# Expert lists built in four column groups, and expert rows scattered straight onto the first layer norm's rows

## The chip, the cores and the metric

One core of a Trainium2 chip runs the whole program in one launch. The metric is the device time of that launch in microseconds (us), as the median of several runs. TensorE is called PE, VectorE DVE, ScalarE ACT, GpSimd POOL and SyncE SP.

## The reference, cut to what matters

The input is x, 16384 tokens of 256 float32. It goes through a selective-scan layer (8 sequences of 2048), a residual and a layer norm, then through a mixture of 16 experts, a residual and a second layer norm. The expert part is:

```
xn      = x / rms(x) * norm_weight
logits  = xn @ router_weight.T + router_bias ;  probs = softmax(logits)
idx     = the 1024 tokens with the largest logit, for each expert
y       = fc2(gelu(fc1(xn[idx])))              # 256 -> 1024 -> 256, own weights per expert
gates   = probs of that expert at idx
output[idx] += y * gates ;  gate_sums[idx] += gates
output  = output / gate_sums where gate_sums > 0, else 0
result  = layernorm(x + output)
```

A token may be chosen by several experts or by none.

## The kernel before, in words

Three phases follow each other, each in a block of its own with a program per engine and semaphores between them.

**Scan phase** (`mamba_phase`). 32 chunks of 512 tokens, 16 states each; an order written out by hand (`PE_AT`, `ACT_AT`, `DVE_AT`, `POOL_AT`) says at which state every other piece of work is placed. It leaves in DRAM the first layer norm's rows `x1`, the rows `table` (x1 scaled by its rms, and 16 probabilities, 272 floats a token) and the router logits. SP's program stores and loads per chunk; one of its DMAs, `zero_acc`, writes zeros over the chunk's rows of `acc` (257 floats a token).

**Expert phase** (`experts_phase`). A first block finds by bisection, for each expert, which tokens are taken, and gives each taken token its slot 0 to 1023, cut in a low part (`slot_lo`, 0 to 127) and a high part (`slot_hi`, 1 to 8; 0 for a token not taken). Its last PE work transposes these (line 1172). The second block runs the experts one after the other, two by two in buffers:

- DVE, `make_hots`: `hot_lo[p, i, ck]` is 1 where token (p, ck) has low slot i (128 by 128 elements a partition, line 1366); `hot_hi` the same for the high part (line 1363), and `where` (lines 1370, 1371) is `hot_hi` times the token's partition and block number, 16 columns for each of 128 blocks ck.
- PE, `make_list` (line 1255): 128 matmuls, one for each ck, with `hot_lo[:, :, ck]` (128 columns) as weights and 16 columns of `where` as moving data, sum into `list_ps` [128, 16]. DVE, `make_idx` (lines 1378, 1380), turns this into the 1024 row numbers.
- POOL, `gather` (line 1425): 8 indirect DMAs fetch rows of `table`. PE, `turn` (line 1267), transposes them, ACT, `copy_turn` (line 1319), copies them out. PE, `fc1` (line 1280), ACT, `gelu` (line 1329), PE, `fc2` (line 1292), DVE, `add_bias` (line 1398), ACT, `times_gate` (line 1339) into `give`, whose 257th column is the gate itself (line 1390).
- POOL, `scatter` (line 1435): 8 indirect DMAs add rows of `give` (257 floats) onto `acc`. The scatter of one expert waits for the landing of that of the expert before.

PE's order is: list and turn of expert 0; then for each expert fc1(e), list(e+1), fc2(e), turn(e+1). DVE's is: gates(e), hots(e+1), idx(e+1), the four bias additions of e. POOL's is: gather(e+1), scatter(e).

**Final phase** (`final_phase`). 32 chunks in four buffers. SP loads `acc` and `x1` (lines 1499, 1500); DVE turns the gate sum into a reciprocal (lines 1515 to 1519), adds acc times it to x1 (line 1522), takes the statistics (1526, 1530, 1533); POOL the root (1560), DVE the shift (1539), ACT the output (1573), and ACT stores it (1577). A buffer is loaded again once ACT has read it.

Of the kernel before, what the change touches and what calls it, by code (L numbers as in the profile page):

```python
# [7 lines left out]
P = 128  # L8
# [71 lines left out]
def mamba_phase(nc, d):  # L80
# [33 lines left out]
    with ExitStack() as ctx:  # L114
# [72 lines left out]
        zeroed, waited, pool_waited, sp_waited = sem("zeroed"), sem("waited"), sem("pool_waited"), sem("sp_waited")  # L187
# [61 lines left out]
        def _(sp):  # L249
# [10 lines left out]
            def zero_acc(c):  # L260
                sp.dma_start(chunk_rows(d["acc"], c),
                             zeros[:].unsqueeze(1).to_broadcast([P, Q, D + 1])).then_inc(zeroed, 16)

# [38 lines left out]
            def body(c, j):  # L302
                par = j % 2
                f = c + 1
                z_made.wait_ge(sp, c)
                sp.sem_inc(sp_waited, 1)
                load_xT(c + 2, par)
                load_xk(c)
                store_b(f, 1 - par)
                load_b(c, par, 2)  # L310
                zero_acc(c)
# [7 lines left out]
            zero_acc(final)  # L319
# [3 lines left out]
            sp.wait_ge(zeroed, 16 * (NCH + 1))  # L323
# [677 lines left out]
def experts_phase(nc, d):  # L1001
# [20 lines left out]
    with ExitStack() as ctx:  # L1022
# [11 lines left out]
        ident_h = sb("ident_h", [P, P], BF16)  # L1034


        with ExitStack() as ctx2:
# [139 lines left out]
        iota_lo = sb("iota_lo", [P, P, J], BF16)  # L1177
# [11 lines left out]
        where_f = sb("where_f", [P, KT])  # L1189
        idx = sb("idx", [P, 2, KT], I32)  # L1190
# [5 lines left out]
        give = sb("give", [P, 2, KT, D + 1])  # L1196
        list_ps = ctx.enter_context(nc.psum_tensor("list_ps", [P, CH], F32))[:, 0:2 * KT]
# [5 lines left out]
            sem("gates_made"))  # L1203
        turned, turn_copied, fc1_made, gelu_made, fc2_made, bias_added, given, added, waited = (
            sem("turned"), sem("turn_copied"), sem("fc1_made"), sem("gelu_made"), sem("fc2_made"),
            sem("bias_added"), sem("given"), sem("added"), sem("waited"))
        PAIRS = -(-KT // 2)
        TURNS = HALVES * KD
# [16 lines left out]
        NC2 = 5  # L1225
        with nc.Block() as block:
            @block.sync
            def _(sp):
# [4 lines left out]
                for dst, src in ((iota_lo, "iota_lo"), (iota_hi, "iota_hi"), (block_no, "block_no"),  # L1233
                                 (part_no, "part_no"), (nw_k, "nw_col")):
# [13 lines left out]
            def _(pe):  # L1248
                def make_list(e):

                    wait(pe, hots, (e + 1) * 4)
                    if e.per or e.base:
                        wait(pe, idx_ops, e * 2)
                    for ck in range(NCK):
# [3 lines left out]
                    mm.then_inc(list_made, 1)  # L1258

                def turn(e, par):  # L1260
                    wait(pe, gathered, (e + 1) * (16 * KT))
                    for n in range(TURNS):
# [21 lines left out]
                def fc2(e, par):  # L1284
                    for q in range(KT):
# [10 lines left out]

                first = Count(None, 0, 0)
                make_list(first)
                turn(first, 0)

                def body(e, par, last):
# [3 lines left out]
                    fc2(e, par)  # L1305
                    if not last:
                        turn(e + 1, 1 - par)
# [4 lines left out]
            def _(act):  # L1312
                def copy_turn(e, par):
                    if e.per or e.base > 1:
                        wait(act, fc1_made, (e + -1) * (HALVES * FT))
                    for n in range(TURNS):
# [15 lines left out]
                def times_gate(e, par):  # L1332
                    wait(act, gates_made, (e + 1) * 1)
                    if e.per or e.base > 1:
                        wait(act, added, (e + -1) * (16 * KT))
                    for n in range(PAIRS):
# [8 lines left out]
                copy_turn(first, 0)  # L1345

                def body(e, par, last):
                    gelu(e, par)
                    times_gate(e, par)
                    if not last:  # L1350
                        copy_turn(e + 1, 1 - par)
# [4 lines left out]
            def _(dve):  # L1356
                def make_hots(e):

                    if e.per or e.base:
                        wait(dve, list_made, e * 1)  # L1360
# [5 lines left out]
                    dve.tensor_tensor(hot_lo[:], lo.unsqueeze(1).to_broadcast([P, P, NB, J]),  # L1366
                                      iota_lo[:].unsqueeze(2).to_broadcast([P, P, NB, J]),
# [4 lines left out]
                                      ALU.mult).then_inc(hots, 1)  # L1372

# [8 lines left out]

                def copy_gates(e, par):
                    wait(dve, gathered, (e + 1) * (16 * KT))
                    if e.per or e.base > 1:
                        wait(dve, added, (e + -1) * (16 * KT))
# [5 lines left out]
                def add_bias(e, par):  # L1392
                    if e.per or e.base:
                        wait(dve, given, e * PAIRS)
                    for n in range(PAIRS):
# [5 lines left out]

                dve.wait_ge(ex_in, 16 * NC2)
                first = Count(None, 0, 0)
                make_hots(first)
                make_idx(first, 0)

                def body(e, par, last):
                    copy_gates(e, par)
                    if not last:
                        make_hots(e + 1)  # L1410
# [249 lines left out]
```

## Time and profile before

| | |
|---|---|
| median of 3 runs | 5610.65 us (5607.6 to 5620.83) |
| the profiled execution's own time | 5598.56 us |
| its span | 5596.8 us |
| busy share of the span | PE 89%, DVE 69%, ACT 62%, POOL 64% |
| mean granted TensorE clock | 0.915 |
| DMA | 355.80 MB, 64 GB/s over the span |

A busy share is a mean over phases with different limits, so the profile is read phase by phase. A busy PE is not a PE at its peak: spans of matmuls overlap, and the pace is read from the distance between starts. `PEclk` is the granted clock, 1.0 for 2.4 GHz and 0.5 for 1.2 GHz.

### The profile page before, as it was taken

What the parts mean: (1) busy time and instruction counts of PE and PEld (TensorE: products, weight loads), DVE (VectorE), ACT (ScalarE), POOL (GpSimd) and SP (SyncE); (2) the same over time, 40 slices, a digit from 0 to 9 for tenths busy, and PEclk for the clock granted to TensorE, in tenths of its full rate; (3) what the DMA queues carried; (4) which work ended last, traced back from release to release, by engine and by line L of the source; (5) the groups of instructions that cost most, each with busy time, mean ns of one, the idle gap of its engine ahead of it and who ended that gap; (6) DMA issues with size and microseconds to landing.
All of it is one profiled execution on the core that took longest, in us unless ns stands there. A gap on an engine that the chain in (4) does not pass through costs nothing. (4 is left out here: it accounts for less than half of the span.)

```text
span 5596.8 us, 73711 instructions
## 1 busy us (share of the span) xinstructions
PE 4967.8 (89%) x22137; PEld 3181.5 (57%) x22137; DVE 3839.6 (69%) x5162; ACT 3468.2 (62%) x5546; POOL 3592.8 (64%) x1266
## 2 busy tenths in 40 slices
PE   6999999999999999999999999999239999999960
PEld 3555555555555555555555555555127777777740
DVE  2898889888888988888888988898551111111117
ACT  3788888888887888877778887788002222222224
POOL 3788888788877888877888877887003333323321
PEclk8999999999999999999999999999558889888885
DMA  1111122111221111221112211112012222222239
GB/s 56 51 58 58 53 69 65 59 56 53 62 74 52 56 59 58 66 62 58 50 58 62 68 56 59 51 57 66 24 42 56 47 60 58 61 52 53 55 85 299
DMA packets 186495, 355.80 MB, mean 64 GB/s; under 512 B 17028, under 2 KB 155844, under 8 KB 165236
## 3 DMA queue, kind: packets, MB, share of 16 engines
q1 hardware_dynamic: 144628, 299.66, 16.9%
q0 software_dynamic: 24576, 34.68, 4.1%
q10 hardware_dynamic: 16896, 16.78, 0.9%
q8 instruction: 176, 2.88, 0.2%
q14 instruction: 219, 1.79, 0.1%
HBM read 262.23 MB, written 88.84 MB: 63 GB/s over the span
## 5 line engine op out<-in xcount | busy, mean ns | idle before, releaser
L939 POOL TENSOR_TENSOR sb_h<-sb_dtu,sb_b_row 128x2048 f32<-128x2048 f32 x512 | 2318.4, 4542 | 546.9 <-PE hT_ps L430 541.9
L812 DVE TENSOR_TENSOR_SCAN sb_h<-da_ps,sb_state,sb_h 128x512 f32<-128x512 f32 x1536 | 1909.4, 1272 | 121.1 <-ACT da_ps L645 101.8
L645 ACT ACTIVATE da_ps<-sb_dt,sb_a_neg 128x512 f32<-128x512 f32 x2050 | 1391.7, 688 | 171.3 <-DVE sb_h L812 150.5
L430 PEld LDWEIGHTS hT_ps<-sb_ident,sb_h 128*128 128x128 f32 x8208 | 993.8, 143 | 809.9 <-issue 465.7
L430 PE MATMUL hT_ps<-sb_ident,sb_h 128*128 128x128 f32 x8208 | 1199.6, 279 | 119.2 <-ACT sb_chT L655 94.0
L436 PE MATMUL sum_ps<-sb_chT,sb_ident 128*128 128x512 f32 x2052 | 1124.3, 633 | 7.9 <-ACT sb_chT L655 7.4
L655 ACT ACTIVATE sb_chT<-hT_ps,sb_cT 128x512 f32<-128x512 f32 x1026 | 703.1, 685 | 377.9 <-PE hT_ps L430 372.8
L828 DVE SCALAR_TENSOR_TENSOR sb_yT<-hT_ps,sb_cT,sb_yT 128x512 f32<-128x512 f32 x1026 | 752.7, 734 | 123.9 <-PE hT_ps L430 119.8
L812 DVE TENSOR_TENSOR_SCAN sb_h<-da_ps,sb_h 128x512 f32<-128x512 f32 x512 | 607.5, 1212 | 171.4 <-POOL sb_h L939 101.9
L1435 POOL DMA_INDIRECT rows_acc<-sb_give,sb_idx x128 | 305.4, 2386 | 396.8 <-ACT sb_give L1339 320.1
L1425 POOL DMA_INDIRECT sb_rows<-rows_table,sb_idx x128 | 122.7, 958 | 661.7 <-DVE sb_idx L1380 475.6
L367 PE MATMUL f_ps<-sb_u,sb_conv_d 128*128 128x512 f32 x1088 | 536.0, 593 | 0.0
L436 PEld LDWEIGHTS sum_ps<-sb_chT,sb_ident 128*128 128x128 f32 x2052 | 337.5, 198 | 328.2 <-ACT sb_chT L655 223.5
L1292 PE MATMUL o_ps<-sb_w,sb_hT 128*128 128x256 f32 x2048 | 479.2, 399 | 0.0
L1339 ACT ACTIVATE sb_give<-sb_yb,sb_gates 128x256 f32<-128x256 f32 x128 | 58.1, 501 | 660.1 <-DVE sb_yb L1398 660.1
L1292 PEld LDWEIGHTS o_ps<-sb_w,sb_hT 128*128 128x128 f32 x2048 | 412.8, 202 | 62.1 <-issue 0.5
L1280 PE MATMUL h_ps<-sb_xeT,sb_w 128*128 128x512 f32 x1024 | 442.6, 593 | 0.2
L1378 DVE COPY sb_where_f<-list_ps 128x8 f32<-128x8 f32 x16 | 2.7, 167 | 578.8 <-PE list_ps L1255 578.8
L1329 ACT ACTIVATE sb_hT<-h_ps,sb_b 128x512 f32<-128x512 f32 x256 | 209.4, 818 | 263.7 <-PE h_ps L1280 263.7
L1398 DVE TENSOR_TENSOR sb_yb<-o_ps,sb_b 128x512 f32<-128x512 f32 x64 | 44.3, 692 | 467.6 <-PE o_ps L1292 467.6
L1280 PEld LDWEIGHTS h_ps<-sb_xeT,sb_w 128*128 128x128 f32 x1024 | 193.3, 190 | 238.6 <-issue 238.3
L1255 PEld LDWEIGHTS list_ps<-sb_where,sb_hot_lo 128*128 128x128 bf16 x2048 | 281.3, 306 | 22.7 <-DVE sb_where L1371 15.7
(154 smaller groups left out, 5756.3 us busy)
## 6 DMA issues: line engine op xcount, KB each, us to landing
sb_b_row<-b_rows SPq DMA_DIRECT2D x130, 1024.0 KB, 5.4
sb_w<-in_W SPq DMA_DIRECT2D x32, 1024.0 KB, 6.4
rows_table<-sb_row SPq DMA_DIRECT2D x33, 544.0 KB
sb_xT<-in_xT SPq DMA_DIRECT2D x34, 512.0 KB, 4.2
rows_acc<-sb_zeros SPq DMA_DIRECT2D x33, 514.0 KB, 7.3
sb_xk<-in_x SPq DMA_DIRECT2D x33, 512.0 KB, 4.0
rows_x<-sb_xk SPq DMA_DIRECT2D x33, 512.0 KB
sb_acc_f<-rows_acc SPq DMA_DIRECT2D x32, 514.0 KB, 6.1
```

Of the source, the lines that this page charges most:

```text
L367: mm = pe.matmul(front("conv", m), conv_d[:, m, k, :], u[:, m, k:k + CH], start=k == 0, stop=k == TAPS - 1, skip_group_check=True)
L430: t = pe.transpose(hT_ps[:, 0 if q in ON_ACT else 1, m * P:(m + 1) * P], h[:, slot, m, q * P:(q + 1) * P], ident[:])
L436: pe.matmul(sum_ps[:, q - 2, :], ident[:], chT[:, q - 2, :], start=False, stop=last, skip_group_check=True).then_inc(summed.sem, 1)
L645: act.activation(da_ps[:, m % 2, :], dt[:, slot, m, :], ACT.Exp, scale=a_neg[:, m, n:n + 1]).then_inc(decayed.sem, 1)
L655: act.activation(chT[:, q - 2, :], hT_ps[:, 0, :], ACT.Copy, scale=cT[:, slot, q, n:n + 1]).then_inc(scaled.sem, 1)
L812: dve.tensor_tensor_scan(h[:, n % 4, m, :], da_ps[:, m % 2, :], h[:, n % 4, m, :], before, ALU.mult, ALU.add).then_inc(scanned.sem, 1)
L828: dve.scalar_tensor_tensor(yT[:, slot, q, :], hT_ps[:, 1, :], cT[:, slot, q, n:n + 1], yT[:, slot, q, :], ALU.mult, ALU.add).then_inc(adde ...
L939: pool.tensor_tensor(h[:, n % 4], dtu[:, slot], b_row[:, n // GN % 2, n % GN, :].unsqueeze(1).to_broadcast([P, M, CH]), ALU.mult).then_inc ...
L1255: mm = pe.matmul(list_ps, hot_lo[:].rearrange("p i b j -> p i (b j)")[:, :, ck], where[:].rearrange("p a i b j -> p (a i) (b j)")[:, :, ck ...
L1280: mm = pe.matmul(h_ps[:, n % 2, 0:HW], w1[:, par, k, f * P:(f + 1) * P], xeT[:, par, k, hf * HW:(hf + 1) * HW], start=k == 0, stop=k == KD ...
L1292: mm = pe.matmul(o_ps[:, n % 2, q % 2, :], hT[:, f, q * P:(q + 1) * P], w2[:, par, f, :], start=f == 0, stop=f == FT - 1)
L1435: pool.indirect_dma_start(out=d["acc"], out_offset=bass.IndirectOffsetOnAxis(ap=idx[:, par, q:q + 1], axis=0), in_=give[:, par, q, :], in_ ...
```

## The change

The scan phase no longer writes zeros to `acc`; there is no `acc`. The probabilities of all tokens are loaded into SBUF during the bisection. Once the first list is made, DVE sums for each token the probabilities of the experts that took it and inverts the sum (`sum_gates`); this goes through a transpose, an ACT copy and two SP stores into a DRAM table `inv`, one float a token. For each expert POOL fetches, after its rows, the inverses of its tokens (`gather_inv`, 8 more indirect DMAs), and the gate becomes probability times inverse. So `give` has 256 columns, and the scatter adds onto `x1` itself. The final phase loads `x1` alone and begins with the statistics.

The list: `hot_lo` is laid out the other way round (block outside, slot inside). The matmul for block ck has the 16 columns of `where` as weights and `hot_lo`'s 128 columns as moving data, and writes 16 partitions at 32 * (ck mod 4) of `quarter_ps`. DVE copies this out and one matmul with `fold` adds the four groups into `list_ps`. The orders change: PE runs fc1(e), list(e+1), fc2 of q 0 and 1, the fold, fc2 of q 2 to 5, half of turn(e+1), fc2 of q 6 and 7, the other half. ACT and DVE are cut accordingly.

```diff
-            def zero_acc(c):
-                sp.dma_start(chunk_rows(d["acc"], c), ...
+                    sp.dma_start(probs[:], d["table"][CH:, D:].rearrange("(b p) e -> p b e", p=P)).then_inc(probs_in, 16)
...
-        hot_lo = sb("hot_lo", [P, P, NB, J], BF16)
+        hot_lo = sb("hot_lo", [P, NB, J, P], BF16)
...
+                sp.wait_ge(inv_copied, 1)
+                sp.dma_start(d["inv"].rearrange("(b p) o -> b (p o)", p=P)[Q:, :], inv_rows[:]).then_inc(inv_stored, 16)
+                sp.dma_start(d["inv"].rearrange("(b p) o -> b (p o)", p=P)[:Q, :], inv_rows[0:Q, :]).then_inc(inv_stored, 16)
...
+                    for ck in range(NCK):
+                        g = ck % GROUPS
+                        mm = pe.matmul(quarter_ps[32 * g:32 * g + 2 * KT, :],
+                                       where[:].rearrange("p a i b j -> p (a i) (b j)")[:, :, ck],
+                                       hot_lo[:].rearrange("p b j i -> p (b j) i")[:, ck, :],
+                                       start=ck < GROUPS, stop=ck >= NCK - GROUPS)
+                        if ck >= NCK - GROUPS:
+                            mm.then_inc(quarters_made, 1)
+                def fold_list(e):
+                    wait(pe, quarters_copied, (e + 1) * 1)
...
-                        mm = pe.matmul(list_ps, hot_lo[:].rearrange("p i b j -> p i (b j)")[:, :, ck],
-                                       where[:].rearrange("p a i b j -> p (a i) (b j)")[:, :, ck],
-                                       start=ck == 0, stop=ck == NCK - 1)
+                    pe.matmul(list_ps, quarter[:], fold[:], start=True, stop=True).then_inc(list_made, 1)
...
                     fc1(e, par)
                     if not last:
                         make_list(e + 1)
-                    fc2(e, par)
+                    fc2(e, par, range(0, 2))
                     if not last:
-                        turn(e + 1, 1 - par)
+                        fold_list(e + 1)
+                    fc2(e, par, range(2, KT - 2))
+                    if not last:
+                        turn(e + 1, 1 - par, range(0, TURNS // 2))
+                    fc2(e, par, range(KT - 2, KT))
+                    if not last:
+                        turn(e + 1, 1 - par, range(TURNS // 2, TURNS))
...
-                    dve.tensor_tensor(hot_lo[:], lo.unsqueeze(1).to_broadcast([P, P, NB, J]),
-                                      iota_lo[:].unsqueeze(2).to_broadcast([P, P, NB, J]),
+                    dve.tensor_tensor(hot_lo[:], lo.unsqueeze(3).to_broadcast([P, NB, J, P]),
+                                      iota_lo[:].unsqueeze(1).unsqueeze(1).to_broadcast([P, NB, J, P]),
                                       ALU.is_equal).then_inc(hots, 1)
...
+                def sum_gates():
+                    dve.wait_ge(probs_in, 16)
+                    dve.scalar_tensor_tensor(taken[:], slot_hi[:].rearrange("p b (e j) -> p j b e", e=E), 0.0,
+                                             probs[:].rearrange("p (j b) e -> p j b e", j=J), ALU.is_gt,
+                                             ALU.mult).then_inc(inv_ops, 1)
...
+                    wait(dve, inv_gathered, (e + 1) * (16 * KT))
                     col = rows[:, par].rearrange("p k d -> p d k")[:, D:, :][:, e.value(), :]
-                    dve.tensor_copy(gates[:, par, :], col)
-                    dve.tensor_copy(give[:, par, :, D], col).then_inc(gates_made, 1)
+                    dve.tensor_tensor(gates[:, par, :], col, inv_own[:, par, :], ALU.mult).then_inc(gates_made, 1)
...
+                def gather_inv(e, par):
+                    for q in range(KT):
+                        pool.indirect_dma_start(
+                            out=inv_own[:, par, q:q + 1], out_offset=None, in_=d["inv"],
...
-                            out=d["acc"], out_offset=bass.IndirectOffsetOnAxis(ap=idx[:, par, q:q + 1], axis=0),
+                            out=d["x1"], out_offset=bass.IndirectOffsetOnAxis(ap=idx[:, par, q:q + 1], axis=0),
...
-                    sp.dma_start(acc[:, r], rows_of(d["acc"], c + 1)).then_inc(loaded[r], 16)
                     sp.dma_start(x1[:, r], rows_of(d["x1"], c + 1)).then_inc(loaded[r], 16)
...
-                        dve.scalar_tensor_tensor(x1[:, r, q, :], acc[:, r, q, 0:D], gate_r[:, r, q:q + 1],
-                                                 x1[:, r, q, :], ALU.mult, ALU.add).then_inc(combined, 1)
```

## Rows read from the trace of the kernel before

**Rows 1.** Windows by phase: start:end, length, busy us of each engine, clock, DMA share, GB/s

```profile
0.00:3950.00 3950.00, 3714.00 (x16661) 2246.88 (x16661) 3362.26 (x4211) 3094.05 (x4969) 3132.50 (x978) 0.96 0.19 59
...
4128.00:4173.00 45.00, 21.35 (x145) 20.79 (x146) 14.40 (x10) 2.02 (x3) 7.85 (x8) 0.50 0.33 122
4173.00:5426.00 1253.00, 1208.95 (x5232) 893.67 (x5230) 201.99 (x184) 305.79 (x447) 420.18 (x248) 0.89 0.24 52
5426.00:5596.80 170.80, 0.00 (x0) 0.00 (x0) 131.73 (x545) 66.36 (x128) 32.29 (x32) 0.50 0.92 295
```

**Rows 2.** Timeline of one expert: start, length, engine, line, operation [idle before <-releaser]

```profile
4200.28 17.47 PE L1255 MATMUL list_ps<-sb_where,sb_hot_lo 128*128 128x16 bf16 x128
...
4217.60 29.25 PE L1292 MATMUL o_ps<-sb_w,sb_hT 128*128 128x256 f32 x128
4217.79 0.17 DVE L1378 COPY sb_where_f<-list_ps 128x8 f32<-128x8 f32 x1 [38.12 <-PE list_ps L1255]
...
4218.97 0.94 POOL L1425 DMA_INDIRECT sb_rows<-rows_table,sb_idx  x1 [51.61 <-DVE sb_idx L1380]
...
4227.69 0.94 POOL L1425 DMA_INDIRECT sb_rows<-rows_table,sb_idx  x1 [0.30 <-issue]
...
4246.89 0.69 DVE L1398 TENSOR_TENSOR sb_yb<-o_ps,sb_b 128x512 f32<-128x512 f32 x1 [6.21 <-PE o_ps L1292]
...
4248.25 8.69 DVE L1366 TENSOR_TENSOR sb_hot_lo<-sb_slot_lo,sb_iota_lo 128x16384 bf16<-128x16384 bf16 x1
...
4249.15 0.42 PEld L1267 LDWEIGHTS turn_ps<-sb_ident,sb_rows 128*128 128x128 f32 x4 [1.66 <-ACT sb_xeT L1319]
...
4249.40 9.03 POOL L1435 DMA_INDIRECT rows_acc<-sb_give,sb_idx  x1 [20.76 <-ACT sb_give L1339]
...
4250.22 12.18 PE L1280 MATMUL h_ps<-sb_xeT,sb_w 128*128 128x512 f32 x28
```

**Rows 3.** Line 1378, once per expert: ns min/median/max, first and last start

```profile
L1378 DVE COPY sb_where_f<-list_ps x16: 165/167/168, 4156.0 to 5314.8; 128x8 f32<-128x8 f32 x16
```

**Rows 4.** Windows of 10 us at the list's start, columns as in Rows 1

```profile
4200.00:4210.00 10.00, 10.00 (x75) 9.78 (x73) 0.00 (x0) 3.22 (x1) 0.00 (x0) 0.67 0.00 0
4210.00:4220.00 10.00, 10.00 (x64) 9.55 (x64) 0.33 (x2) 0.00 (x0) 0.94 (x1) 0.50 0.01 2
```

**Rows 5.** Timeline: the bf16 transposes at clock 0.5, and two matmuls with fresh weights

```profile
4119.20 3.71 PE L1172 MATMUL cut_ps<-sb_ident_h,sb_part_h 128*128 128x128 bf16 x32 [24.50 <-DVE sb_part_h L1145]
...
3962.02 0.50 PEld L1159 LDWEIGHTS cnt_ps<-sb_counts,sb_same 128*128 128x128 f32 x2 [17.26 <-DVE sb_above L1080]
```

**Rows 6.** Groups of the expert phase, shapes apart: xcount | busy us, mean ns | idle before

```profile
L1398 DVE TENSOR_TENSOR sb_yb<-o_ps,sb_b 128x512 f32<-128x512 f32 x64 | 44.3, 692 | 467.6 <-PE o_ps L1292 467.6
...
L1363 DVE TENSOR_TENSOR sb_hot_hi<-sb_slot_hi,sb_iota_hi 128x1024 bf16<-128x1024 bf16 x15 | 10.3, 688 | 0.0
```

**Rows 7.** Line 1435, the scatter: ns min/median/max, first and last start

```profile
L1435 POOL DMA_INDIRECT rows_acc<-sb_give,sb_idx x128: 1551/1557/9257, 4249.4 to 5419.0; - x128
```

**Rows 8.** Timeline of the first expert: its list

```profile
4138.38 17.59 PE L1255 MATMUL list_ps<-sb_where,sb_hot_lo 128*128 128x16 bf16 x128 [15.47 <-DVE sb_where L1371]
```

**Rows 9.** Final phase: one window of 25 us, and two groups of line and operation

```profile
5525.00:5550.00 25.00, 0.00 (x0) 0.00 (x0) 20.17 (x83) 11.11 (x22) 5.35 (x6) 0.50 1.01 318
...
L1573 ACT ACTIVATE sb_out_f<-sb_x_f,sb_shift_f,sb_rstd_f 128x256 f32<-128x256 f32 x128 | 66.4, 589 | 121.7 <-DVE sb_shift_f L1539 115.7 <-ACT sb_out_f L1573 6.0
L1522 DVE SCALAR_TENSOR_TENSOR sb_x_f<-sb_acc_f,sb_gate_r,sb_x_f 128x256 f32<-128x256 f32 x128 | 53.5, 480 | 1.1
```

**Rows 10.** DMA issues: queue, count, KB each, median us from issue to landing

```profile
rows_acc<-sb_zeros SPq DMA_DIRECT2D x33, 514.0 KB, 7.3
...
sb_rows<-rows_table,sb_idx POOLq DMA_INDIRECT x128, 2.8
rows_acc<-sb_give,sb_idx POOLq DMA_INDIRECT x128, 3.9
b_rows<-sb_rest SPq DMA_DIRECT2D x33, 32.0 KB, 1.6
```

More of the change, by code:

```diff
@@ L1189, in experts_phase @@
         where_f = sb("where_f", [P, KT])
+        quarter = sb("quarter", [P, P])
+        fold = sb("fold", [P, 2 * KT])
         idx = sb("idx", [P, 2, KT], I32)
@@ L1282, in fc1, with fc2 @@
                             mm.then_inc(fc1_made, 1)
-                def fc2(e, par):
-                    for q in range(KT):
+                def fc2(e, par, qs):
+                    for q in qs:
                         if q % HT == 0:
@@ L1297, in _ @@
                 first = Count(None, 0, 0)
+                pe.wait_ge(ex_in, 16 * NC2)
+                pe.wait_ge(cleared, 1)
                 make_list(first)
-                turn(first, 0)
+                fold_list(first)
+                turn(first, 0, range(TURNS))
+                pe.wait_ge(inv_ops, 4)
+                pe.transpose(inv_ps, inv[:], ident[:]).then_inc(inv_turned, 1)
                 def body(e, par, last):
@@ L1312, in _, with copy_turn @@
             def _(act):
-                def copy_turn(e, par):
-                    if e.per or e.base > 1:
+                def copy_turn(e, par, turns):
+                    if turns[0] == 0 and (e.per or e.base > 1):
                         wait(act, fc1_made, (e + -1) * (HALVES * FT))
-                    for n in range(TURNS):
+                    for n in turns:
                         hf, k = divmod(n, KD)
@@ L1330, in gelu, with times_gate @@
                                            bias=b1[:, par, f:f + 1]).then_inc(gelu_made, 1)
[L1332 to L1336, printed above, removed]
+                def times_gate(e, par, pairs):
+                    if pairs[0] == 0:
+                        wait(act, gates_made, (e + 1) * 1)
+                        if e.per or e.base > 1:
+                            wait(act, added, (e + -1) * (16 * KT))
+                    for n in pairs:
                         wait(act, bias_added, e * PAIRS + (n + 1))
@@ L1344, in _ @@
                 act.wait_ge(ex_in, 16 * NC2)
-                copy_turn(first, 0)
+                copy_turn(first, 0, range(TURNS))
+                act.wait_ge(inv_turned, 1)
+                act.activation(inv_rows[:], inv_ps, ACT.Copy).then_inc(inv_copied, 1)
                 def body(e, par, last):
                     gelu(e, par)
-                    times_gate(e, par)
+                    times_gate(e, par, range(0, PAIRS - 1))
                     if not last:
-                        copy_turn(e + 1, 1 - par)
+                        copy_turn(e + 1, 1 - par, range(0, TURNS // 2))
+                    times_gate(e, par, range(PAIRS - 1, PAIRS))
+                    if not last:
+                        copy_turn(e + 1, 1 - par, range(TURNS // 2, TURNS))
                 experts(act, body)
@@ L1404, in _ @@
                 make_hots(first)
+                copy_quarters(first)
                 make_idx(first, 0)
+                sum_gates()
                 def body(e, par, last):
@@ L1410, in body @@
                         make_hots(e + 1)
+                        copy_quarters(e + 1)
+                    add_bias(e, par, range(0, 1))
+                    if not last:
                         make_idx(e + 1, 1 - par)
-                    add_bias(e, par)
+                    add_bias(e, par, range(1, PAIRS))
                 experts(dve, body)
@@ L1621, in host_layout @@
     bf = lambda v, shape: np.ascontiguousarray(np.broadcast_to(v, shape)).astype(half)
-    a["iota_lo"] = bf(np.arange(P)[None, :, None], (P, P, J))
+    a["iota_lo"] = bf(np.arange(P)[None, :], (P, P))
+    fold = np.zeros((4, 32, 2 * KT), np.float32)
+    fold[:, :2 * KT] = np.eye(2 * KT, dtype=np.float32)
+    a["fold"] = fold.reshape(P, 2 * KT)
     a["iota_hi"] = bf(np.arange(1, KT + 1)[None, :, None], (P, KT, J))
@@ L1633, in build @@
 def build(nc, d, T, D, E):
-    for name, width in (("x1", D), ("table", D + E), ("acc", D + 1)):
+    for name, width in (("x1", D), ("table", D + E), ("inv", 1)):
         d[name] = nc.dram_tensor("rows_" + name, (T + CH, width), F32, kind="Internal").ap()
```

89 lines of the change are left out of this document (54 added, 35 removed).

## The prediction

> **What bounds the kernel now.** I read the windows by phase first [rows 1], because a mean busy share hides the limits. The scan phase takes 3950 us with PE busy for 94% of it and the DMA engines for 19%. The experts take 1253 us behind a start of 45 us, with PE busy for 96% at a mean clock of 0.89. The final phase takes 171 us with no PE work, at a DMA share of 0.92. Two phases with two limits are thus open to this change: PE's order of work in the one, bytes in the other.
>
> Then the timeline of one expert [rows 2]. PE goes through fc1, list, fc2 and turn with hardly a gap, so every us taken from one of them is a us of the period. The period is (5314.8 - 4217.8) / 14 = 78.36 us, from the copy after the second list to the one after the sixteenth [rows 2, 3]. Its parts: the list, from its first start to the copy, 17.5 us. Fc2 at full clock is four pairs, one bias addition apart: 0.69 + 6.21 = 6.90 us, so 27.6 us. The turn lasts from the end of fc2 (just before the last bias addition, 4246.7) to fc1's first matmul (4250.2), 3.5 us, of which 1.66 is a wait for ACT in the middle. Fc1 is 2 x 8 x 2 products, each two instructions in float32: 64 matmuls, and 28 of them took 12.18 us with a tail of 0.6, so 0.43 each and 27.5 us. These make 76.1; the missing 2.2 us is fc2 at half clock (here its 128 matmuls took 29.25 us, tail included). The clock windows [rows 4] show why: the granted clock is 0.67 in the list's first 10 us and 0.50 in the next, that is 2.4 GHz for some 3.4 us and then 1.2, and PE had done nothing but list matmuls for those 3.4 us when it fell. The list went at 75 matmuls in the window with the fall, 0.133 us each, and at 0.137 over all: its pace isn't set by the array's clock.
>
> **The change part by part.**
>
> *The list.* 128 matmuls remain, but with 16 columns of weights and 128 contiguous moving columns. The nearest row for 128 moving bf16 columns is the transposes of line 1172 [rows 5]: 32 in 3.71 us, with the last one's tail some 0.106 us apart, at 1.2 GHz. At 2.4 GHz that is 0.053 us, if nothing overlaps and weights hide beside the matmul before, as 16 columns should. Bounds: from below 0.013 us (four groups wholly at once), from above 0.25 us (weights and matmul one after the other, as the two of line 1159 [rows 5]). I take 0.053: 6.8 us for the list, against 17.5. PE then streams without pause, so I take the clock to stay at 1.0, and fc2 gets its 2.2 us back. The fold adds one matmul, about 0.3 us; DVE's copy of [128, 128] before it is hidden by fc2 of q 0 and 1, 6.9 us.
>
> *The turn.* Four groups of transposes at 0.42 to 0.45 us [rows 2] stay, 1.75 us; the wait for ACT goes, because fc2 of q 6 and 7 lies in the middle. What is late next is the gather. From the fold: the first bias addition 0.7 and the index operations with their copy 0.5, POOL's first issue 0.8 after them (4217.79 to 4218.97 less the two operations), the last issue 8.7 after that (4218.97 to 4227.69), landing 2.8 [rows 10]: 13.5 us. PE reaches the turn after 4 q of fc2 and the fold, 14.1 us. It fits, by half a us.
>
> So the period becomes 27.5 + 6.8 + 27.6 + 1.8 + 0.3 = 64.0 us, 14.4 less, 15 times: **-216 us**.
>
> *The second gather.* Eight more issues, bounded by 1.25 us each (as the first gather's) and by 1.86 (as the scatter's, 1.56 + 0.30); a 4-byte row should be no dearer than a 1088-byte one, so 1.25. The inverses are there 10 us after the rows, at 23.5 us after the fold; fc1 starts at 22.7. `copy_gates` waits for them on DVE, and behind it is queued `make_hots`, for which the next list waits at 50.2.
>
> *hot_lo.* 16384 elements took 8.69 us [rows 2]. Now the slot value is read in place 128 times where 8 neighbours were read in turn. The bound from below is the same 8.7 us; the bound from above is the pace at which DVE takes one element where it took two: 1024 bf16 elements and 512 float32 ones both take 0.69 us [rows 6], so twice as long, 17.4 us. I take 17.4, since DVE no longer gets neighbouring elements from one operand. In the Trainium skill, Vector Engine (DVE) Microarchitecture Reference, section 5.1, one element read again and again as a source of a two-source 2-byte operation ran at one result a cycle; by that rule the trace's 8.69 us would double as well. Hots then end at about 43 us after the fold, 7 us ahead of the list's start: hidden, except at the start.
>
> *POOL behind hot_lo.* The first scatter of an expert, issued while hot_lo ran, took 9.03 us instead of 1.56 and ended 1.5 us after hot_lo did [rows 2]; the maximum over all is 9.26 [rows 7]. So with 17.4 us it is held till 43.2, seven more at 1.86 follow, and the last lands 3.9 us after issue [rows 10]: 58.6. The next index operations wait for that, at 64.8. It hides with 6 us to spare.
>
> *The start.* Before the first list hot_lo costs 8.7 us more. That list runs at clock 0.5, 13.6 us against 17.6 [rows 8]: -4.0; fold and copy +0.8. Then a chain that was not there: after the turn, PE's transpose and ACT's copies 1.2, a store 0.5 + 1.6 as that of b_rows [rows 10], POOL 0.5, eight gathers and landing 11.6, gates and hots 19.8: 35.2 us, against 27.5 of fc1. Stall 7.7 us. Together **+13 us**. If hot_lo stays fast, -3.
>
> *The final phase.* In its middle the DMA share is 1.01 at 318 GB/s [rows 9]. A chunk moves 514 + 512 + 512 KB, 1.575 MB, 4.95 us; 32 of these are 158 us of the 171. Without acc it is 1.049 MB, 3.3 us at the same rate, 106 us: **-53 us**. DVE loses 53.5 us of line 1522 [rows 9]; ACT's 66 us with its 32 issues comes to under 85. Bounds: if the round through a buffer limits, about 4 us a chunk, -30; if only the 1028-byte rows were slow, -63.
>
> *The scan phase.* 33 zero writes go [rows 10]. At a DMA share of 0.19 [rows 1] no engine waits for these bytes: 0. If SP's queue mattered, a few us.
>
> Sum against the profiled execution's own 5598.6: -216 + 13 - 53 = -256, 5342.6. It lies 12 us below the median of the runs shown, so the forecast is **5355**. A measurement here tells 0.3%, 17 us, from no change.
>
> **The rivals.**
>
> *The four groups overlap in full.* Then the list is 1.7 us, the period 58.9; -292 for the experts, +3 at the start, -53: about 5269. Against it: two instructions a block must still be issued. The Trainium skill, TensorEngine Tiling (Array Packing), section Theoretical Speedup, gives up to 4 times for 32 columns or fewer. No row here shows two matmuls side by side.
>
> *The clock falls in the list all the same.* It fell 3.4 us into the old one. Then 64 matmuls run at 0.053 and 64 at 0.106, 10.2 us, and fc2 keeps its 2.2 us: period 69.6, -131 + 13 - 53: 5440. It counts if the chip takes 16 columns of weights for little work.
>
> *POOL becomes the bound.* The loop from fold over both gathers, hots, held scatter to landing is 58.6 us at 1.25 us an inverse gather, and each 0.1 more costs 0.8. It binds past 2.0 us. At 2.75 the period is 69.8, -129 + 13 - 53: 5442. For it: POOL is held by DVE already. Against: the first gather's even 1.25 us.
>
> *Slower: weights and matmul don't overlap in column groups.* The place is make_list. At 0.25 us each [rows 5] it takes 32 us: +12.9 us of period with the other gains, 15 times +194, the start +32, final -53: 5784. It turns slower than before once a block takes over 0.166 us. Against: every stream in the trace hides its weights, the old list's 128 strided columns too.
>
> *The change doesn't do what it says:* hot_lo's price falls on each expert. It needs hots to end later than 50 us after the fold, 7 us later than reckoned; then it is the POOL case.
>
> **How the numbers follow.** Forecast 0.50; full overlap 0.17; clock 0.13; POOL 0.12; slower 0.06; none of these, about as before, 0.02. The range of 5275 to 5460 takes in the forecast, most of the full overlap and the next two. Faster 0.92, same 0.02, slower 0.06.
>
> **What would show it.** A period of 64 us between the copies to `where_f`; list matmuls 0.053 us apart; PEclk at 1.0 through the list; hot_lo at 17.4 us; the first scatter of each expert at some 18 us; fc1 right behind the turn; final phase 118 us at a DMA share near 1. Wrong if the list takes over 10 us, or if DVE's hots end at fc1's end.

## The result and the profile after

The changed kernel takes 5281.28 us (median, 5277.26 to 5289.02), and the kernel before beside it on the same chip 5614.27. The ratio is 0.9404 (0.9389 to 0.9419). The profiled execution took 5277.26 us, its span 5275.5, against 5598.56 and 5596.8 before.

The windows by phase answer to [rows 1], with the same columns. Their bounds are the marks of this trace: end of the scan phase, first `hot_lo`, first fc1 matmul, first instruction of the final phase.

```profile
0.00:3964.00 3964.00, 3723.22 (x16661) 2249.20 (x16661) 3361.73 (x4211) 3094.91 (x4969) 3131.86 (x978) 0.96 0.17 54
...
4142.00:4184.50 42.50, 8.02 (x147) 7.21 (x148) 25.98 (x11) 2.06 (x3) 10.35 (x8) 0.54 0.35 128
4184.50:5162.90 978.40, 948.91 (x5264) 643.98 (x5262) 337.01 (x186) 277.61 (x447) 669.01 (x376) 0.99 0.31 67
5162.90:5275.50 112.60, 0.00 (x0) 0.00 (x0) 65.74 (x320) 66.34 (x128) 32.25 (x32) 0.50 0.91 298
```

With the same marks in both traces, the scan phase is 13.4 us longer (3964.1 against 3950.7), the way from the first `hot_lo` to the first fc1 1.6 shorter (42.6 against 44.2), the experts 274.9 shorter (978.3 against 1253.2) and the final phase 58.1 shorter (112.6 against 170.7): 321.2 in all, and with 0.1 of the bisection the 321.3 between the spans. The mean clock of the expert phase rose from 0.89 to 0.99.

The timeline of one expert answers to [rows 2]. The last row is the next expert's copy to `where_f`.

```profile
4288.32 0.29 PE L1283 MATMUL list_ps<-sb_fold,sb_quarter 128*128 128x16 f32 x2
...
4288.46 14.06 PE L1318 MATMUL o_ps<-sb_w,sb_hT 128*128 128x256 f32 x64
...
4290.46 1.02 POOL L1493 DMA_INDIRECT sb_rows<-rows_table,sb_idx  x1 [5.96 <-DVE sb_idx L1429]
...
4299.31 0.95 POOL L1493 DMA_INDIRECT sb_rows<-rows_table,sb_idx  x1 [0.30 <-issue]
...
4302.36 1.04 PE L1293 MATMUL turn_ps<-sb_ident,sb_rows 128*128 128x128 f32 x8
...
4309.30 0.94 POOL L1502 DMA_INDIRECT sb_inv_own<-rows_inv,sb_idx  x1 [0.30 <-issue]
...
4311.01 27.63 PE L1306 MATMUL h_ps<-sb_xeT,sb_w 128*128 128x512 f32 x64
...
4311.82 0.17 DVE L1452 TENSOR_TENSOR sb_gates<-sb_rows,sb_inv_own 128x8 f32<-128x8 f32 x1 [0.78 <-DMA sb_inv_own<-rows_inv,sb_idx]
...
4312.67 17.22 DVE L1409 TENSOR_TENSOR sb_hot_lo<-sb_slot_lo,sb_iota_lo 128x16384 bf16<-128x16384 bf16 x1
4312.80 18.59 POOL L1512 DMA_INDIRECT rows_x<-sb_give,sb_idx  x1 [2.56 <-issue]
...
4338.58 2.23 PE L1271 MATMUL quarter_ps<-sb_hot_lo,sb_where 128*16 128x128 bf16 x128
...
4342.89 1.56 POOL L1512 DMA_INDIRECT rows_x<-sb_give,sb_idx  x1 [0.30 <-issue]
...
4348.56 0.16 DVE L1427 COPY sb_where_f<-list_ps 128x8 f32<-128x8 f32 x1
```

The list takes 2.23 us where it took 17.5, and PE passes from fc2 to the turn, from there to fc1 and on to the list without a gap. The group of the copies gives the period and answers to [rows 3].

```profile
L1427 DVE COPY sb_where_f<-list_ps x16: 154/155/167, 4164.9 to 5062.0; 128x8 f32<-128x8 f32 x16
```

The second copy starts at 4229.82, so the period is (5062.0 - 4229.8) / 14 = 59.44 us. The windows of 10 us around the list, in place of [rows 4], show the clock at 1.00 throughout.

```profile
4332.00:4342.00 10.00, 10.00 (x150) 5.87 (x149) 0.29 (x1) 3.84 (x5) 8.47 (x6) 1.00 0.66 73
4342.00:4352.00 10.00, 10.00 (x49) 8.86 (x48) 0.93 (x3) 0.91 (x2) 3.88 (x4) 1.00 0.31 41
```

The start has a row that the prediction did not have. Here is its timeline, up to the second list.

```profile
4141.93 17.22 DVE L1409 TENSOR_TENSOR sb_hot_lo<-sb_slot_lo,sb_iota_lo 128x16384 bf16<-128x16384 bf16 x1
...
4160.29 3.65 PE L1271 MATMUL quarter_ps<-sb_hot_lo,sb_where 128*16 128x128 bf16 x128 [24.02 <-DVE sb_where L1414]
...
4165.17 3.77 DVE L1435 SCALAR_TENSOR_TENSOR sb_taken<-sb_slot_hi,sb_probs 128x2048 f32<-128x2048 bf16 x1
4166.26 3.71 POOL L1493 DMA_INDIRECT sb_rows<-rows_table,sb_idx  x1 [218.78 <-DVE sb_idx L1429]
...
4198.89 0.17 DVE L1452 TENSOR_TENSOR sb_gates<-sb_rows,sb_inv_own 128x8 f32<-128x8 f32 x1 [26.32 <-DMA sb_inv_own<-rows_inv,sb_idx]
...
4217.85 3.65 PE L1271 MATMUL quarter_ps<-sb_hot_lo,sb_where 128*16 128x128 bf16 x128 [5.41 <-DVE sb_where L1414]
```

`taken`, the first operation of `sum_gates`, reads two operands from SBUF, and POOL's first gather is held beside it: 3.71 us instead of the 1.20 that the first gather of the kernel before took. The second list waits 5.41 us for DVE, because DVE's gates waited for the first inverses, and it then runs in 3.65 us like the first one. The windows of the two lists show both at half clock.

```profile
4160.00:4164.00 4.00, 3.65 (x128) 3.40 (x128) 0.14 (x1) 0.00 (x0) 0.00 (x0) 0.50 0.01 4
4217.80:4221.50 3.70, 3.65 (x129) 3.45 (x129) 0.00 (x0) 0.00 (x0) 0.00 (x0) 0.50 0.02 4
```

Of the final phase, one window and the wait of its first operation, in place of [rows 9]:

```profile
5200.00:5225.00 25.00, 0.00 (x0) 0.00 (x0) 15.67 (x78) 15.50 (x31) 7.38 (x8) 0.50 1.01 331
```

```profile
DVE sb_stats_f L1591 <- DMA sb_x_f<-rows_x: 25.6, 28, 3.8
```

The DMA engines are full, now at 331 GB/s, and DVE waits 28 times for the load.

### The profile page after: what moved, and what is told of

It is laid out like the page before. It is cut to its first block and busy times, and to the rows that moved or that the text cites. A ratio compares the mean times of both kernels' runs of the same rounds, so it can differ in the third digit from the quotient of the medians.

```text
span 5275.5 us, 73356 instructions
## 1 busy us (share of the span) xinstructions
PE 4703.6 (89%) x22170; PEld 2920.5 (55%) x22170; DVE 3920.5 (74%) x4943; ACT 3440.9 (65%) x5547; POOL 3843.5 (73%) x1394
## 5 line engine op out<-in xcount | busy, mean ns | idle before, releaser
L429 PE MATMUL sum_ps<-sb_chT,sb_ident 128*128 128x512 f32 x2052 | 1138.6, 641 | 8.6 <-ACT sb_chT L648 8.1
L1512 POOL DMA_INDIRECT rows_x<-sb_give,sb_idx x128 | 433.4, 3386 | 113.6 <-ACT sb_give L1377 74.3
L1318 PE MATMUL o_ps<-sb_w,sb_hT 128*128 128x256 f32 x2048 | 452.6, 381 | 0.0
L1318 PEld LDWEIGHTS o_ps<-sb_w,sb_hT 128*128 128x128 f32 x2048 | 387.0, 191 | 51.5 <-issue 0.7
L1366 ACT ACTIVATE sb_hT<-h_ps,sb_b 128x512 f32<-128x512 f32 x256 | 184.5, 721 | 245.9 <-PE h_ps L1306 245.9
L1409 DVE TENSOR_TENSOR sb_hot_lo<-sb_slot_lo,sb_iota_lo 128x16384 bf16<-128x16384 bf16 x16 | 275.6, 17223 | 0.0
L352 PE MATMUL f_ps<-sb_xT,sb_w_in 128*128 128x512 f32 x544 | 260.0, 603 | 16.4 <-DVE sb_d_diag L877 16.4
```

What stands on the lines that cost most here:

```text
L429: pe.matmul(sum_ps[:, q - 2, :], ident[:], chT[:, q - 2, :], start=False, stop=last, skip_group_check=True).then_inc(summed.sem, 1)
L1318: mm = pe.matmul(o_ps[:, n % 2, q % 2, :], hT[:, f, q * P:(q + 1) * P], w2[:, par, f, :], start=f == 0, stop=f == FT - 1)
L1409: dve.tensor_tensor(hot_lo[:], lo.unsqueeze(3).to_broadcast([P, NB, J, P]), iota_lo[:].unsqueeze(1).unsqueeze(1).to_broadcast([P, NB, J, P ...
L1512: pool.indirect_dma_start(out=d["x1"], out_offset=bass.IndirectOffsetOnAxis(ap=idx[:, par, q:q + 1], axis=0), in_=give[:, par, q, :], in_o ...
```

## The experiments

The first question was why the list takes a third of the forecast: whether four column groups overlap, or something else made the 16-column matmuls fast. The second was how the two halves of the change add up, and what the third edit, the turn cut in two, is worth. A difference of one profile's scan phase is left out of all readings; why, the last runs of this section say.

**One column group.** All 128 matmuls write the first group and accumulate there.

```diff
-                        g = ck % GROUPS
+                        g = 0
-                                       start=ck < GROUPS, stop=ck >= NCK - GROUPS)
+                                       start=ck == 0, stop=ck == NCK - 1)
```

> Every block of the list writes the same 16 partitions, so all 128 matmuls go to one column group; the rest is the changed kernel. Theory (in the changed kernel four matmuls run side by side, each in its own column group): the list goes from 2.2 us to 128 x 0.053 = 6.8 us at full clock and from 3.65 to 13.6 us for the first one at half clock, period from 59.4 to 64.0 us, total 5281 + 15 x 4.6 + 10 = 5360 us. Rival (16 columns of weights make the matmul short by themselves, the groups overlap nothing): the list stays at 2.2 us and the total at 5281. Second question: if the granted clock falls within this longer list, the period is about 3 us longer still, some 5410.

5363.08 us, ratio 0.9549 (0.9533 to 0.9565). Period 64.58. Two lists of its timeline, one period apart:

```profile
4344.84 7.33 PE L1271 MATMUL quarter_ps<-sb_hot_lo,sb_where 128*16 128x128 bf16 x128
...
4409.37 7.33 PE L1271 MATMUL quarter_ps<-sb_hot_lo,sb_where 128*16 128x128 bf16 x128
```

With one group the prediction's own sum comes out: 6.8 us forecast, 7.33 measured; a matmul follows the one before after (7.33 - 0.22) / 127 = 0.056 us (0.22 is one matmul's own duration). The rest of the fall, from 7.3 to 2.2 us, is due to the groups. The edit changes two things at once: which columns of the array a matmul uses, and whether it accumulates onto the same 16 partitions of PSUM as the one before. No run separates them. The clock stays at 1.00 in this longer list as well:

```profile
4345.00:4352.00 7.00, 7.00 (x128) 7.00 (x126) 0.00 (x0) 0.64 (x1) 4.82 (x4) 1.00 0.64 67
```

**Two column groups,** to see whether the gain goes by the number of groups.

```diff
-                        g = ck % GROUPS
+                        g = ck % 2
-                                       start=ck < GROUPS, stop=ck >= NCK - GROUPS)
+                                       start=ck < 2, stop=ck >= NCK - 2)
```

> The kernel after, but the 128 matmuls of the list alternate between two column groups instead of four. Theory (groups run side by side, and within one group a matmul follows the one before it after 55 ns, as the run with one group showed): two matmuls per 55 ns, 3.5 us for a list at full clock and some 3.8 with its tail, period 59.45 + 1.5 = 61.0 us, experts 24 us longer than after, some 5305. Rival 1 (what makes four groups fast is that something other than the group is free, so that two groups already reach the 16 to 17 ns pace): list 2.2 us, period 59.45, 5281. Rival 2 (only all four together overlap): list 7.3 us, period 64.6, 5363.

5305.65 us (5300.29 to 5312.67), ratio 0.945 (0.9435 to 0.9465), period 61.02. Its list:

```profile
4341.82 3.77 PE L1271 MATMUL quarter_ps<-sb_hot_lo,sb_where 128*16 128x128 bf16 x128
...
4402.84 3.77 PE L1271 MATMUL quarter_ps<-sb_hot_lo,sb_where 128*16 128x128 bf16 x128
```

The theory's list, period and total were met. Per matmul the distances are 0.056, (3.77 - 0.22) / 127 = 0.028 and (2.2 - 0.22) / 127 = 0.0156 us for one, two and four groups: 2.0 and 3.6 times the pace.

**The list alone,** and **the scatter alone.** The first is the changed kernel with `acc`, its zeros and the old gates; the second has the old list on the new scatter. The heart of each edit, against the changed kernel:

```diff
--- the list alone
+            def zero_acc(c):
+                sp.dma_start(chunk_rows(d["acc"], c),
+                             zeros[:].unsqueeze(1).to_broadcast([P, Q, D + 1])).then_inc(zeroed, 16)
-        give = sb("give", [P, 2, KT, D])
+        give = sb("give", [P, 2, KT, D + 1])
...
--- the scatter alone
-        hot_lo = sb("hot_lo", [P, NB, J, P], BF16)
+        hot_lo = sb("hot_lo", [P, P, NB, J], BF16)
-                        mm = pe.matmul(quarter_ps[32 * g:32 * g + 2 * KT, :],
+                        mm = pe.matmul(list_ps, hot_lo[:].rearrange("p i b j -> p i (b j)")[:, :, ck],
...
```

> The kernel before with the list in four groups, the other hot_lo layout and the new orders alone; acc, its zeros and the old final phase stay. If the two parts of the change don't touch each other: period 59.4 us against 78.4, 15 x 19 = -285, start +9 for hot_lo and -14 for the first list, no stall before the second list, final phase 171 us: 5614 - 290 = 5324. Rival (the gain needs the scatter part too, or the parts hinder each other through POOL): period off 59.4 by over 1 us.

> The changed kernel with the old list, old hot_lo layout and old orders. The second gather hides: period stays at 78.4 us, final phase 113 us against 171, no zeros: 5614 - 58 = 5556. Rival (the second gather or the held scatter costs time of its own with the old order): period over 79 us, total over 5570. Rival (the zero writes cost time in the scan phase): total under 5545.

The list alone: 5323.73 us, ratio 0.9481 (0.9465 to 0.9497), period 59.32, final phase 169.1. The scatter alone: 5562.26, 0.9902 (0.9885 to 0.9918), period 78.41, final phase 113.2. Against 5619.17 of the kernel before beside them that is -295.4 and -56.9, which would put the whole change at 5266.8. It takes 5281, 14 more, but each of these ratios is known to about 9 us only, so the medians alone don't show that the parts are in each other's way.

The traces do, once the scan phase is left out. From the first `hot_lo` to the end it is 1468.1 us before, 1176.7 with the list alone (-291.4), 1416.1 with the scatter alone (-52.0) and 1133.5 with both (-334.6): 8.8 us are lost where the two meet. In the list alone the second list follows fc1 at once in 2.12 us. In the changed kernel there are the stall of 5.4, 1.5 us for the cold second list and 15 x 0.12 us of period, 8.7 in all. The 2.5 us of the held first gather are not among them: the scatter alone has them too (3.71 us, against 1.20 in the list alone). The scatter alone has no stall, since its `hot_lo` takes 8.68 us.

**The turn in one piece.** All of turn(e+1) after the last of fc2.

```diff
-                    fc2(e, par, range(2, KT - 2))
+                    fc2(e, par, range(2, KT))
-                        turn(e + 1, 1 - par, range(0, TURNS // 2))
-                    fc2(e, par, range(KT - 2, KT))
-                    if not last:
-                        turn(e + 1, 1 - par, range(TURNS // 2, TURNS))
+                        turn(e + 1, 1 - par, range(TURNS))
```

> The changed kernel with the turn in one piece behind fc2, as before. Theory (the cut hides the wait for ACT in the middle of the turn): 1.8 us of idle PE come back for each of 15 experts, 5281 + 27 = 5308, and the gather has 7 us more to land. Rival (the cut is worth nothing, since gelu or the gather ends last anyway): 5281.

5309.95 us, ratio 0.9449 (0.9433 to 0.9465), period 61.26, 1.8 more than after. PE's only wait from the third list to the end of the experts:

```profile
PE turn_ps L1293 <- ACT sb_xeT L1353: 21.3, 15, 1.4
```

The wait for ACT is back on every expert, 1.4 us of the 1.8.

**The inverses twice.** Each of the 8 inverse gathers is issued a second time into another column, so that POOL's loop grows by 10 us.

```diff
-                    for q in range(KT):
+                    for rep in range(2):
+                      for q in range(KT):
```

> The changed kernel with every inverse gathered twice, 16 small gathers of 1.25 us an expert instead of 8. The loop that runs through POOL, from the fold over both gathers, hots, held scatter to its landing, is 58.7 us in the trace of the changed kernel against a period of 59.4, and the next index operations come about a us after the fold. Theory (that loop is nearly the bound): it grows by 10 us to 68.7, the period to about 67.8, total 5281 + 15 x 8.4 = 5407 us, and PE idles before the fold's followers. Rival (the gathers are hidden as long as POOL isn't busy all the time; POOL would be busy for 77% of the period): total within 10 us of 5281.

5354.15 us, ratio 0.9546 (0.9518 to 0.9575), period 64.35. This is 73 us over the changed kernel, where binding gave 126 and hiding at most 10. The waits of its steady part, then POOL's timeline of one expert:

```profile
DVE sb_where_f L1427 <- DMA rows_x<-sb_give,sb_idx: 27.5, 13, 3.8
```

```profile
4590.49 1.62 POOL L1513 DMA_INDIRECT rows_x<-sb_give,sb_idx  x1 [0.30 <-issue]
4592.41 1.75 POOL L1513 DMA_INDIRECT rows_x<-sb_give,sb_idx  x1 [0.30 <-issue]
4594.47 16.81 POOL L1513 DMA_INDIRECT rows_x<-sb_give,sb_idx  x1 [0.30 <-issue]
```

POOL's loop does bind: on every expert the copy to `where_f` waits until the scatter before has landed, a wait that the changed kernel doesn't have. What the expectation missed is that the last inverses need 2.4 us from issue to the gates. In the changed kernel POOL stands idle in that time, since the last rows to give are not ready (2.56 us before its scatter). Here they are, and one or two scatters go out ahead of `hot_lo`, which saves 1.9 or 3.7 us. From copy to landing the loop was 4342.89 + 3.9 - 4289.20 = 57.6 us; with 10.0 more and 1.9 or 3.7 less it is 65.7 or 63.9, and the measured 64.35 lies between. The single experts show both lengths: 65.3 to 65.5 us from copy to copy where one scatter went ahead, mostly 63.5 to 63.9 where two did.

The doubled inverses also push the gates and with them the hots back, and PE now waits for the hots before every list:

```profile
PE quarter_ps L1271 <- DVE sb_where L1414: 40.0, 15, 15.7
```

15.7 of the 40.0 us stand before the second list, where the changed kernel has its 5.4. So a second loop, over gates, hots and list, is nearly as long as POOL's: where two scatters went ahead, the copy waited for the landing for as little as 0.3 us.

**The low digits in pairs.** What the one-element operand costs, and a version that avoids it: the 128 low digits of a slot column are first written twice each, side by side, so that `hot_lo` compares two neighbouring elements of both operands at a time.

```diff
+                    dve.tensor_copy(lo2[:, par], lo.unsqueeze(3).to_broadcast([P, NB, J, 2])).then_inc(lo_made, 1)
+                    wait(dve, lo_made, e * 1 + 1)
-                    dve.tensor_tensor(hot_lo[:], lo.unsqueeze(3).to_broadcast([P, NB, J, P]),
+                    dve.tensor_tensor(hot_lo[:].rearrange("p b j (i t) -> p (b j) i t", t=2),
+                                      lo2[:, par].rearrange("p b j t -> p (b j) t").unsqueeze(2).to_broadcast([P, NCK, P // 2, 2]),
...
```

> The changed kernel with the slot values stored twice side by side (a copy of 128 x 256 elements before hot_lo), so that hot_lo's three operands all have two neighbours in their innermost dimension. Theory (17.2 us is the one-element pace of DVE, forced by the value read in place): hot_lo falls to 8.7 us, the first list comes 8.3 us sooner, the stall of 5.8 us before the second list goes, the first scatter of each expert takes 9.3 us instead of 18.6; the period stays at 59.4, since PE bounds it: 5281 - 14 = 5267. Rival (the layout of the output, not the operand, costs the time): hot_lo stays at 17.2 and the total at 5281. Rival (POOL's held scatter does delay the period): period under 59.2 and total under 5262.

5254.55 us (5248.52 to 5269.33), ratio 0.9374 (0.9343 to 0.9405).

```profile
L1413 DVE TENSOR_TENSOR sb_hot_lo<-sb_lo,sb_iota_lo x16: 8691/8693/8694, 4131.4 to 4998.0; 128x16384 bf16<-128x16384 bf16 x16
```

`hot_lo` is back at 8.69 us; the copy ahead of it takes 0.29. The period stays at 59.39. The gain lies at the start: 33.9 us to the first fc1 instead of 42.6, and experts of 969.5 instead of 978.3, since the second list no longer waits. That is 17.5 us. The median fell by 27, so the kernel comes once more below.

**Hots first.** `make_hots(e+1)` ahead of `copy_gates(e)`, so that the hots don't wait for the inverses.

```diff
+                    if not last:
+                        make_hots(e + 1)
                     copy_gates(e, par)
                     if not last:
-                        make_hots(e + 1)
```

> The changed kernel with DVE building the next expert's hots before it takes the gates, so that hots no longer wait for the inverses. Theory (the stall of 5.8 us before the second list is the chain over the inverses): it goes and nothing else changes, 5281 - 6 = 5275. Rival (later gates delay the products with the gate and so the scatter): period over 59.6 us, total over 5284.

5288.07 us, ratio 0.9428 (0.9399 to 0.9457): 7 more, not 6 less. That is less than the interval, but the trace from the first `hot_lo` on has the same 7 more (1140.4 us for 1133.5). The period is 59.45, so the rival's reason is wrong as well. POOL's timeline at the start:

```profile
4169.57 3.71 POOL L1494 DMA_INDIRECT sb_rows<-rows_table,sb_idx  x1 [217.66 <-DVE sb_idx L1429]
...
4177.55 16.83 POOL L1494 DMA_INDIRECT sb_rows<-rows_table,sb_idx  x1 [0.30 <-issue]
```

The second `hot_lo`, freed from its wait, now starts while POOL issues the first gathers, and holds the fifth for 16.83 us. From the first `hot_lo` to fc1 it is 58.3 us instead of 42.6; the experts give back 7.6.

**Pairs, hots first and `sum_gates` behind the first gather,** the three together.

```diff
+                    dve.wait_ge(gathered, 16 * KT)
                     dve.scalar_tensor_tensor(taken[:], ...
...
+                    if not last:
+                        make_hots(e + 1, 1 - par)
...
```

> Pairs and hots first together, and the sum of the gates waits for the first gather to land, so that its operation of 3.8 us no longer holds POOL's first gather (3.71 us in the changed kernel, 0.95 without). Theory: -8.3 for the first hot_lo, -5.8 for the stall, -2.8 for the first gather: 5281 - 17 = 5264. Rival (the sum, done later, brings the inverses too late and the second list stalls again): 5267 or above, with a wait before the second list.

5262.75 us (5250.94 to 5279.59), ratio 0.9387 (0.9351 to 0.9423): no better than the pairs alone (1117.7 us from the first `hot_lo` on, 1115.2 with the pairs). The first gather is free (1.20 us), so it was `taken` that held it, but PE then waits 3.7 us for DVE's inverted sums before fc1: 35.7 us to fc1, 33.9 with the pairs alone.

**Three runs side by side:** the changed kernel, the pairs, and the zeros put back, on one chip.

```diff
--- the zeros put back
+            def zero_acc(c):
+                sp.dma_start(chunk_rows(d["acc"], c),
+                             zeros[:].unsqueeze(1).to_broadcast([P, Q, D + 1])).then_inc(zeroed, 16)
```

> The changed kernel once more, unchanged, as the partner of the two runs beside it on this chip. 5281, ratio to before 0.940. Its profile's scan phase may be anywhere in 3950 to 3972 us, as in the executions so far; period 59.4 us.

> The kernel with the low digit of the slots copied into pairs before the one-hot, once more, in more rounds. In its first trace the start was 8.7 us and the experts 8.8 us shorter than in the kernel after, 17.5 us together, and the scan phase 10.7 us shorter, which the edit can't touch. Theory (the scan phase's length is chance): 17.5 us under the run of the changed kernel beside it, ratio to it 0.9967, some 5264. Rival (the gain of 27 us is real and part of it lies where no mark shows it): 5254, 0.995 of its partner.

> The kernel after, with the 33 zero writes of before put back into the scan phase, onto a buffer that nobody reads. Theory (no engine waits for these bytes or for SP's queue): no difference to the changed kernel beside it, within 0.2%, and a DMA share in the scan phase of 0.19 again instead of 0.17. Rival (the writes had cost something in the scan phase that the removal gave back): over 10 us longer than its partner, and a scan phase beyond 3972 us.

The changed kernel: 5281.02 us (5275.05 to 5287.94), ratio 0.940 (0.9386 to 0.9414). The pairs: 5257.88 (5247.4 to 5274.27), 0.9362 (0.9343 to 0.9381). The zeros back: 5284.68 (5278.42 to 5286.48), 0.9408 (0.9395 to 0.9421). The scan phase, in the same window of the trace with the zeros and of the one without:

```profile
0.00:3964.00 3964.00, 3725.34 (x16661) 2245.96 (x16661) 3360.32 (x4211) 3097.05 (x4969) 3133.50 (x978) 0.96 0.19 59
```

```profile
0.00:3964.00 3964.00, 3730.60 (x16661) 2253.65 (x16661) 3361.07 (x4211) 3095.99 (x4967) 3133.60 (x978) 0.96 0.17 54
```

The scan phase was 3965.2 us with the zeros, 3968.2 without. The bytes are seen in the DMA share (0.19 against 0.17), not in the time. Over all traces its length lies between 3950.7 (the kernel before) and 3971.5 (turn in one piece). Only the zero writes differ in the scan code of these kernels, and the two traces of one and the same pairs kernel give 3953.4 and 3970.3. So the 13 us by which the changed kernel's first trace is longer there is scatter between executions. The pairs are faster than the changed kernel in both comparisons, by 27 and 23 us in the medians and by 17 in the marks of either trace (34.2 and 970.4 the second time, against 42.8 and 978.9). I take 17 as shown; whether the 6 to 10 beyond it are more than scatter of the scan phase stays open.

## Why the prediction was right, and where its sizes were off

The forecast was 5355 us, the result 5281.28: right in sign, 74 us too high, and only 6 us inside the low end of the range, which the full overlap had set and not the forecast's own mechanism for the list. Against the profiled execution the sum was 5342.6, and 5277.3 came: 65 us. The terms account for them: the experts -68, the start -6, the final phase -5, the scan phase +13, -66 with rounding.

**The step that was mis-sized is the list:** "At 2.4 GHz that is 0.053 us, if nothing overlaps". The 0.053 was right for one group (0.056 measured), the condition was wrong. The groups overlap, the list takes 2.2 us instead of 6.8, and 15 x 4.6 = 69 us is the experts' whole miss: period 59.44 for a forecast of 64.0, -284 for -216. What happened is close to the first rival, given 0.17, which had a list of 1.7 us, a period of 58.9 and 5269. Its reason against, that two instructions a block must still be issued, set no limit above 0.0156 us. The Trainium skill, TensorEngine Tiling (Array Packing), section Theoretical Speedup, promises up to 4 times for 32 columns or fewer; the runs agree with 2.0 and 3.6 times for two and four groups.

**The clock** stayed at 1.00 in the list, and fc2 got its 2.2 us back, as forecast. It stayed at 1.00 also in the 7.33 us of the one-group list, so this doesn't hang on the list being short. (In the old list it fell 3.1 us in and not 3.4: the window of [rows 4] starts 0.28 us before the list.)

**The turn** was right: 27.6 + 27.5 + 1.8 + 0.3 and the list make 59.4. The gather, said to fit by half a us, does: its last issue at 4299.31 and 2.8 us of landing give 4302.1, PE's first transpose is at 4302.36.

**The second gather** costs 1.25 us an issue, as taken. The gates come 23.5 us after the fold (4311.82 less 4288.32), as forecast.

**`hot_lo`** takes 17.22 us for a forecast of 17.4, and is hidden. Its hots end 42.6 us after the fold (4330.20 + 0.68), forecast 43. The rule of the Trainium skill, Vector Engine (DVE) Microarchitecture Reference, section 5.1, agrees on both sides: 17.22 with one element read again and again, 8.69 once the pairs give it two.

**POOL's loop** takes 4342.89 + 3.9 - 4288.32 = 58.5 us from the fold, forecast 58.6. But the margin of 6 us was reckoned against a period of 64; against 59.44 the copy comes 1.8 us after the last landing. The run with doubled inverses shows the bound: past that margin POOL's loop is the period. A faster list would by itself bring little more.

**The start** was put at +13. It is -1.6 before the first fc1, and the experts' 274.9 are 8.8 short of 15 x 18.91 = 283.7: +7.2 together. The stall of 7.7 is there with 5.4. Missing in the sum were that `taken` holds the first gather, 2.5 us, and that the second list runs cold, 1.5; too dear was the first list at half clock, 3.65 us for 13.6.

**The final phase** is 112.6 us for 118: the mechanism was right (DMA share 1.01, DVE waiting for the load), the rate was taken from the kernel before at 318 GB/s and is 321 to 331 now. **The zeros** cost nothing that can be told from scatter, as said.

**A sum that does not hold** is in the rival of weights and matmul one after the other. With a list of 32 us and the other gains the period is 27.5 + 32 + 27.6 + 1.8 + 0.3 = 89.2 us, 10.9 more than before; its 12.9 leaves fc2 at half clock without saying so. By its own terms the rival had some 5753 us and not 5784. No run came near either.

## What to carry to other kernels

When the weights have few columns, find out whether column groups overlap before taking a serial price: it is one constant in the kernel to go from one group to two and four, and here it was the largest term. When a step gets faster, reckon every hidden loop's margin again against the new period and not the old one; here 6 us became 1.8. Work that is hidden in the loop is bare at its start, and a long DVE operation placed beside POOL's first DMA issues can cost nearly its own length there (15.7 of 17.2 us in the run with hots first).

## What the runs showed of the hardware that I had not expected

- Matmuls with 16 bf16 columns of weights and 128 moving columns follow each other after 0.056 us in one column group, 0.028 in two and 0.0156 in four, with fresh weights for each one, at a granted clock of 1.00.
- The same 128 products with the operands swapped, 128 strided columns of weights and 16 moving, went at 0.137 us each [rows 2], and the clock fell in them [rows 4]. With 16 columns of weights it stayed at 1.00, even in the 7.33 us of the one-group list.
- POOL's indirect DMA issues are held by DVE's operations on two SBUF operands whatever the direction: a scatter 18.6 us beside 17.22, a gather 3.71 beside `taken`'s 3.77 and 16.83 beside the early `hot_lo`. At 8.69 us, with the pairs, `hot_lo` held them just as well (8.35). The reduction that follows `taken` reads one operand: it runs 2.29 us from 4168.97, and the gather issued beside it at 4170.27 takes 0.96, the usual.
